# A decoder layer: preparation, exact branch and cross-attention in one program

## The edit

The preparation, the branch and the cross-attention become one program: each engine runs the three parts one after the other, with no common end between them. The buffers of the preparation now lie in those of the cross-attention (`pr`, `outs`, `slots`). The mean, centring, squares and variance of block 1 are done at the end of the first program, and in the preparation each block's are done a block ahead. Sync alone loads the key rows, by head group, between the query stores. GpSimd fills only the half of the value tile that the value rows leave free, in six pieces. The flag is taken ahead of the last value rows and the last block's parts. The last block's fourth reciprocal is taken by ScalarE as exp(-ln).

```diff
 # end of the first program
+                centred(NB + 1)                      # VectorE, ahead of normed(NB - 1)
+                squares(NB + 1)                      # ScalarE, after rms(NB - 1)
+                mean(NB + 1)                         # TensorE
+                out_norm(NB - 1)
                 for t in range(KD):
...
-                out_norm(NB - 1)
                 output(NB - 1)
+                variance(NB + 1)
 # Sync
-            def load_key_parts(engine, r):
-                engine.dma_start(k_op[r * HD:(r + 1) * HD], k_dram[K_PART[r]].rearrange("(h j) n -> j h n", j=HD)[:, :, 0:KEYS]).then_inc(k_row, 16)
+            def load_key_parts(sp, g):
+                heads = slice(4 * g, 4 * g + 4)
+                for r in range(NPR):
+                    sp.dma_start(k_op[r * HD:(r + 1) * HD, heads],
+                                 k_dram[K_PART[r]].rearrange("(h j) n -> j h n", j=HD)[:, heads, 0:KEYS]).then_inc(k_row[g], 16)
...
+                load_key_parts(sp, 0)
+                store(0)
+                load_key_parts(sp, 1)
+                sp.wait_ge(s_qout[0], 16 * 3)
+                sp.wait_ge(s_mout, 16)
+                first_queries(0)
+                first_queries(1)
+                store(1)
+                load_key_parts(sp, 2)
+                first_queries(2)
+                store(2)
+                load_key_parts(sp, 3)
+                first_queries(3)
+                store(3)
 # GpSimd
-                pool.memset(v_pad[:], 1.0).then_inc(v_set, 1)
+                for e in range(2):
+                    for k0, k1 in ((0, 4), (4, 8), (8, KT)):
+                        free = v_pad[:, k0:k1].rearrange("p t (u e j) d -> p (t u) e j d", u=2, e=2)
+                        pool.memset(free[:, :, e, :, HD - HD * e:2 * HD - HD * e], 1.0).then_inc(v_set, 1)
 # TensorE: order of the preparation
-                mean(1)
+                mean(2)
                 values(0)
                 values(1)
+                queries(1)
+                variance(2)
                 lengths(0)
                 values(2)
                 values(3)
-                for b in range(1, NB):
-                    variance(b)
-                    values(3 * b + 1)
-                    values(3 * b + 2)
-                    queries(b)
-                    if b + 1 < NB:
-                        mean(b + 1)
-                    lengths(b)
-                    values(3 * b + 3)
+                mean(3)
+                queries(2)
+                variance(3)
+                lengths(1)
...
+                lengths(3)
+                values(8)
+                values(9)
                 pe.wait_ge(s_bmax, 2)
                 pe.matmul(psum[0:1, 7, 0:1], b_low[:], ones[0:H, 0:1], start=True, stop=True).then_inc(s_few, 1)
+                for kt in range(10, KT):
+                    values(kt)
 # cross-attention: TensorE, ScalarE
+                prepare_tensor(pe)
+                exact_tensor(pe)
+                pe.wait_ge(v_in, 2 * KT)
+                pe.wait_ge(v_set, 6)
                 steps(0, True)
...
+                            if step in (1, 2) and e == 0:
+                                act.wait_ge(s_qp2, NB - 2 + step)
...
+                def last_inverse():
+                    act.wait_ge(s_dn, 4 * NB)
+                    act.activation(rden, rden, ACT.Ln).then_inc(s_lrd, 1)
+                    act.wait_ge(s_lrd, 1)
+                    act.activation(rden, rden, ACT.Exp, scale=-1.0).then_inc(s_rd, 1)
```

More of the change, by code:

```diff
@@ L423, in centred @@
                     own = b % NB
-                    dve.tensor_tensor(cent[:], x_t[:, :, own * BLK:(own + 1) * BLK], psum[:, 3:4, :].to_broadcast([P, KD, BLK]),
+                    if b == NB + 1:
+                        dve.wait_ge(s_xn, NB + 1)
+                    bank = 3 if b <= NB else 4
+                    dve.tensor_tensor(cent[:], x_t[:, :, own * BLK:(own + 1) * BLK], psum[:, bank:bank + 1, :].to_broadcast([P, KD, BLK]),
                                       ALU.subtract).then_inc(s_cent, 1)
@@ L586, in mean @@
                     for k in range(KD):
-                        mm = pe.matmul(psum[:, 3, :], mean_w, x_t[:, k, own * BLK:(own + 1) * BLK], start=k == 0, stop=k == KD - 1)
+                        mm = pe.matmul(psum[:, 3 if b <= NB else 4, :], mean_w, x_t[:, k, own * BLK:(own + 1) * BLK], start=k == 0, stop=k == KD - 1)
                     mm.then_inc(s_mean, 1)
@@ L592, in variance @@
                     for k in range(KD):
-                        mm = pe.matmul(psum[:, 4, :], mean_w, sq[:, k, :], start=k == 0, stop=k == KD - 1)
+                        mm = pe.matmul(psum[:, 4 if b <= NB else 1, :], mean_w, sq[:, k, :], start=k == 0, stop=k == KD - 1)
                     mm.then_inc(s_var, 1)
@@ L807, in decoder_layer @@
         exact = sb("exact", [1, 1], I32)
-        with ExitStack() as st, nc.Block() as block:
-            def sbk(name, shape, dt=F32):
-                return st.enter_context(nc.sbuf_tensor(name, shape, dt))
[L812 to L824, removed]
+        slot_rows = nc.dram_tensor("slot_rows", (P * SPAN, 2), F32, kind="Internal").ap()
@@ new lines, in decoder_layer, with sbb @@
+        xn_rows = nc.dram_tensor("xn_rows", (N + P, D), F32, kind="Internal").ap()
+        y_rows = nc.dram_tensor("y_rows", (N + P, D), F32, kind="Internal").ap()
+        e_int = sb("e_int", [1, TILES], I32)
+        fresh = sb("fresh", [1, TILES], I32)
+        place = sb("place", [1, TILES], I32)
+        with ExitStack() as st:
+            def sbb(name, shape, dt=F32):
+                return st.enter_context(nc.sbuf_tensor(name, shape, dt))
+            pr = sbb("pr", [P, 3, 4, BLK])
+            outs = sbb("outs", [P, 6, BLK])
+            osb = outs[:, 0:2]
+            on = outs[:, 2:4]
+            rden = outs[:, 4, :]
+            slots = sbb("slots", [P, SPAN * 2])
+            sums_row = [[HD] * 32, [0] * 32]
+            GR = KT * 4
+            q_len = pr[0:H, 0]
+            q_sq = pr[:, 1, 0:2]
+            qq_at = [pr[:, 1, 2:4], pr[:, 2, 0:2]]
+            qp = outs[:].rearrange("p s n -> p (s n)").bitcast(BF16).rearrange("p (a n k t) -> p a n k t", a=2, n=3, k=KD)
+            x_bv = slots[:, 0:D]
+            q_bias = sbb("q_bias", [P, KD])
+            shift = sbb("shift", [H, NB, BLK], BF16)
+            b_top = sbb("b_top", [H, NB])
+            b_all = sbb("b_all", [H, 1])
+            b_low = sbb("b_low", [H, 1])
+            vps, v_in, v_set, ld_bv = (sem("k_" + n) for n in ("vps", "v_in", "v_set", "ld_bv"))
+            k_row = [sem("k_row_%d" % g) for g in range(4)]
+            q_mean, q_cent, q_sqd, q_var, q_lnv, q_rstd, q_xn = (sem("q_" + n) for n in ("mean", "cent", "sq", "var", "lnv", "rstd", "xn"))
@@ L828, in decoder_layer, with queries_out, keys_in, prepare_sync @@
             s_qout = [sem("q_qout_%d" % n) for n in range(2)]
-            def load_key_parts(engine, r):
-                engine.dma_start(k_op[r * HD:(r + 1) * HD], k_dram[K_PART[r]].rearrange("(h j) n -> j h n", j=HD)[:, :, 0:KEYS]).then_inc(k_row, 16)
[L833 to L839, removed]
+            def queries_out(engine):
+                engine.wait_ge(s_qout[0], 16 * 3 * (NB // 2))
+                engine.wait_ge(s_qout[1], 16 * 3 * (NB // 2))
+            def load_key_parts(sp, g):
[3 more added lines that the diff above has]
+                                 k_dram[K_PART[r]].rearrange("(h j) n -> j h n", j=HD)[:, heads, 0:KEYS]).then_inc(k_row[g], 16)
+            def keys_in(pe, g):
+                pe.wait_ge(k_row[g], 16 * (NPR + 1 if g == 0 else NPR))
+            def prepare_sync(sp):
+                def store(b):
                     sp.wait_ge(s_qp1, b + 1)
@@ L857, in _, with first_queries @@
-            @block.scalar
-            def _(act):
-                def squares(b):
-                    act.wait_ge(s_cent, b)
-                    if b > 1:
[L862 to L868, removed]
+                def first_queries(g):
+                    load_query_parts(sp, 0, g)
+                    load_query_shifts(sp, 0, g, s_qop[g])
@@ new lines, in prepare_scalar, with deviations @@
+            def prepare_scalar(act):
+                def squares(b):
+                    act.wait_ge(q_cent, b - 1)
+                    if b > 2:
+                        act.wait_ge(q_var, b - 2)
+                    act.activation(sq[:], cent[:], ACT.Square).then_inc(q_sqd, 1)
+                def deviations(b):
+                    if b > 1:
+                        act.wait_ge(q_var, b - 1)
+                    act.activation(lnv[:], psum[:, 1, :], ACT.Ln, bias=eps_ln[:, 0:1]).then_inc(q_lnv, 1)
+                    act.wait_ge(q_lnv, b)
@@ L869, in deviations @@
                     if b > 1:
-                        act.wait_ge(s_xn, b - 1)
-                    act.activation(rstd[:], lnv[:], ACT.Exp, scale=-0.5).then_inc(s_rstd, 1)
+                        act.wait_ge(q_xn, b - 1)
```

(167 more changed lines are left out.)

74 lines of the change are left out of this document (32 added, 42 removed).

## What the kernel has to compute

```python
# x: (1, 2048, 256); ctx: (1, 1601, 256); 16 heads of 16; float32
x = x + attn(layernorm(x))                  # gated linear attention, in chunks
x = x + xattn(layernorm(x), ctx)            # cross-attention
x = x + ffn(layernorm(x))                   # 16 experts, the best 4 of each row

def xattn(query, ctx):
    Q = heads(query @ W_q.T + b_q)
    K = heads(ctx @ W_k.T + b_k)
    V = heads(ctx @ W_v.T + b_v)
    attn = softmax(einsum('bhqd,bhkd->bhqk', Q, K) / sqrt(16))
    return concat(einsum('bhqk,bhkd->bhqd', attn, V)) @ W_o.T + b_o
```

## Baseline

| | |
|---|---|
| time, median of 3 (lowest to highest) | 1344.89 us (1341.12 to 1346.08) |
| the profiled execution: time, span | 1339.67 us, 1338.1 us |
| TensorE products, busy | 1237.4 us (92%) |
| VectorE, ScalarE, GpSimd, busy | 426.1, 668.3, 374.8 us |
| chain that ended last: TensorE's share | 71% |
| preparation and exact branch, from the second program's start to the first scores | 223.3 to 288.2 us |
| cross-attention, first scores to the last head group's product | 288.2 to 696.5 us |

### One profiled run, no edit

The page is one execution under the profiler, slowest core; times in us unless marked ns, Lnnn a source line. Parts: engine busy times, 40 slices in busy tenths (PEclk is TensorE's granted clock), DMA queues, the critical chain, the costliest instruction groups (busy, mean ns, idle before and its releaser), DMA issues.

```text
span 1338.1 us, 29851 instructions
## 1 busy us (share of the span) xinstructions
PE 1237.4 (92%) x10812; PEld 827.6 (62%) x10812; DVE 426.1 (32%) x841; ACT 668.3 (50%) x1216; POOL 374.8 (28%) x397
## 2 busy tenths in 40 slices
PE   7899997859999999999992799999999999999995
PEld 2456554423333333333331699999999999999994
DVE  2787885631322343242343011111111111111111
ACT  3442342349999998998970232332333323333231
POOL 1341331000000140140145333433433334334331
PEclk9999999979999999999996899999999999999998
DMA  6111112930000100110024474657423722526222
GB/s 236 40 47 36 38 34 33 169 117 14 26 14 29 39 16 25 36 24 1 33 85 200 144 239 103 196 156 246 111 35 74 249 38 37 159 53 209 35 36 79
DMA packets 50833, 116.83 MB, mean 87 GB/s; under 512 B 11233, under 2 KB 34353, under 8 KB 43425
## 3 DMA queue, kind: packets, MB, share of 16 engines
q1 hardware_dynamic: 31568, 88.22, 19.7%
q0 software_dynamic: 18368, 24.98, 9.8%
q10 hardware_dynamic: 818, 2.51, 1.2%
HBM read 203.98 MB, written 23.07 MB: 170 GB/s over the span
## 4 chain that ended last, share of the span: by engine, by line
PE 71%; ACT 2%; issue 2%; DVE 1%; POOL 1%; DMA 1%; POOLq 0%; DVEq 0%; ACTq 0%
PE psum L1773 21%; PE psum L1781 20%; PE psum L1660 13%; PE psum L1649 12%; ACT pr L1376 2%; PE psum L1764 1%; POOL slot_rows L1308 1%; PE psum L1674 1%; PE psum L1703 0%; PE psum L1794 0%; PE psum L1694 0%; DMA y_rows<-q_room,idx 0%; PE psum L1681 0%; DVE rden L1415 0%; DMA slots<-slot_rows 0%
## 5 line engine op out<-in xcount | busy, mean ns | idle before, releaser
L1376 ACT ACTIVATE pr<-psum 128x1024 f32<-128x1024 f32 (+1 forms) x416 | 383.2, 1075 | 33.4 <-PE psum L1649 33.4
L1395 ACT ACTIVATE q_room<-psum,arena 128x128 f32<-128x128 f32 x632 | 180.2, 368 | 422.4 <-PE psum L1773 422.4
L1773 PEld LDWEIGHTS psum<-q_room,arena 128*128 128x128 f32 x2528 | 294.5, 192 | 5.7 <-issue 0.8
L1773 PE MATMUL psum<-q_room,arena 128*128 128x128 f32 x2528 | 295.2, 275 | 1.2 <-DVE q_room L1607 1.2
L1781 PE MATMUL psum<-arena,q_room 128*128 128x256 f32 x1264 | 285.7, 379 | 0.0
L1781 PEld LDWEIGHTS psum<-arena,q_room 128*128 128x128 f32 x1264 | 234.1, 190 | 28.6
L1649 PE MATMUL psum<-q_room,arena 97*32 97x512 bf16 (+1 forms) x3264 | 221.0, 381 | 11.2 <-PEq L1044 11.2
L1660 PE MATMUL psum<-pr,v_pad 128*32 128x512 f32 (+1 forms) x1664 | 222.8, 604 | 2.1 <-ACT pr L1376 1.5
L1328 POOL DMA_INDIRECT y_rows<-q_room,idx x79 | 125.5, 1589 | 301.1 <-DVE q_room L1616 258.3
L1649 PEld LDWEIGHTS psum<-q_room,arena 97*32 97x32 bf16 (+1 forms) x3264 | 96.1, 97 | 174.2 <-issue 131.4
L1614 DVE TENSOR_TENSOR yb<-psum,arena 128x256 f32<-128x256 f32 x79 | 33.5, 424 | 251.9 <-PE psum L1781 251.9
(11 more groups left out here) (225 smaller groups left out, 943.0 us busy)
## 6 DMA issues: line engine op xcount, KB each, us to landing
arena<-in_f_w_dram SPq DMA_DIRECT2D x81, 1028.0 KB
arena<-in_f_w_dram SPq DMA_DIRECT2D x81, 1024.0 KB
q_room<-q_parts SPq DMA_DIRECT2D x96, 64.0 KB
ekd<-ek SPq DMA_DIRECT2D x128, 32.0 KB, 1.9
q_parts<-qp SPq DMA_DIRECT2D x12, 256.0 KB, 3.8
k_parts<-kp SPq DMA_DIRECT2D x12, 208.0 KB, 2.3
arena<-k_parts ACTq DMA_DIRECT2D x3, 800.5 KB
arena<-k_parts SPq DMA_DIRECT2D x3, 800.5 KB
```

What stands on the lines that cost most here:

```text
L1376: act.activation(pr[0:rows, step % 3, 2 * e:2 * e + 2, :], psum[0:rows, b:b + 2, :], ACT.Exp).then_inc(s_ex, 1)
L1395: act.activation(hid[:, a, f, :], psum[:, 2 * a + b, (f % 4) * P:(f % 4 + 1) * P], ACT.Gelu, bias=w1[:, a, KD * F + f:KD * F + f + 1]).the ...
L1773: mm = pe.matmul(psum[:, 2 * a + b, (f % 4) * P:(f % 4 + 1) * P], w1[:, a, k * F + f * P:k * F + (f + 1) * P], xgt[:, a, k, :], start=k == ...
```

## A guess before measuring

TensorE's in-order stream was taken to bound the kernel. Scores about 20 us earlier, about 2 us off the last reciprocal, against possible 1 us costs in the first program's tail and routing loads: about 20 us less, 1324 us (1315 to 1333).

## On the chip

The kernel now needs 1.1% less time.

| | before | after |
|---|---|---|
| time, median of 4 (lowest to highest) | 1343.01 us (1340.94 to 1346.08) | 1328.95 us (1326.54 to 1331.03) |
| ratio, 95% interval | | 0.9893 (0.9863 to 0.9923) |
| the profiled execution's span | 1338.1 us | 1326.3 us |
| second program's start to first scores | 223.3 to 288.2: 64.9 us | 225.1 to 263.5: 38.4 us |
| first scores to the end of the attention's last product | 288.2 to 696.5: 408.3 us | 263.5 to 688.7: 425.2 us |

The kernel is 14 us faster. The preparation is 26.5 us shorter and the end of the attention 3.5 us; the attention itself, whose work is unchanged, is 16.9 us longer. The second program began 1.8 us later; over the executions of this study with the changed first program it began between 221.1 and 225.1 us, so a difference of that size between two single executions means nothing. The stretches above are read from their own starts.

What follows compares the result with a forecast made beforehand.

Steps and rivals of the forecast that it cites:

- the 20 us: Whole kernel: scores start at about 268 us, not 288.2, which is 20 us; the sum was also about 20 us less.
- The routing loads: Attention's sixth step: the loads, now behind the last query store while the scores run, may hold TensorE 1 us.
- The preparation: Before the first scores: about 39 us of TensorE's work, about 5 us of waits and 1 us for the flag.
- The fills of the value tile: Preparation: six small fills of half the value tile free VectorE, which stood 5.64 us behind one fill.
- The tail of the first program: End of the first program: block 1's mean and variance, about 1.9 us each, move there; may cost 1 us.
- The last reciprocal: Kernel's end: the 3.36 us reciprocal becomes two ScalarE steps of 0.69 and 0.63 us, about 2 us less.
- The way to slower: Preparation: ring stays at 13 us, the single queue lags 10 us, scores start near 293 us; time 1350 us; slower 0.02.
- the ring: Preparation: normalising a block waits through statistics, ScalarE, VectorE and query product, 13.03 us per block; norms a block ahead open it.

## Afterwards

### Why the prediction was right, and where its terms were off

The median fell from 1343.01 to 1328.95 us; the forecast was 1324 us with a range of 1315 to 1333 us. The way and the range were right, but 14 of the 20 us came, and two large terms were off in opposite directions. That the time fell into the range is in part luck: with the wait in the attention gone, as the forecast nearly had it, the kernel took 1308.1 us, below the range.

**The main cause: 24.7 us of earlier start, 16.9 us given back at one wait.** The score products began at 263.5 us of the profiled execution, not at 288.2. Then, at the attention's sixth step, TensorE stood 15.54 us in front of a product of the routing, whose tables Sync loads behind its last query store, and 1.4 us more went in the low clock behind that wait and in the steps around it. The size of the wait varies: in an execution with the same order on Sync, and only the last reciprocal changed, it was 17.53 us. With the four table loads alone moved to the front of Sync's program the wait was gone, the attention took 407.2 us instead of 425.2, and the kernel 1308.1 us. With TensorE held back until all stores had landed, the scores began 25 us later after the program's start, and the kernel took 1334.1 us, only 5.1 us more: so little of the earlier start had been kept.

**The routing loads, "1 us at the sixth step".** This is the term that failed. The forecast saw that the loads now stood behind the last store while the scores run, and put the wait at 1 us without a sum for when that store would land. The last shift took 10.5 us to land. The DMA engines had been full from 243.4 us on, and the tables, which wait for that landing, were issued only 4 us sooner after the program's start than before the change (60.6 us against 64.8). Issuing the tables ahead of that landing, with nothing else moved, left a wait of 9.8 us and 1325.2 us: what is left is the backlog in the queue, and 3.8 us is the round of waiting for the landing.

The size of the wait comes from both sides. The forecast had the scores start 45 us after the program's start; with the 11.1 us from there to the routing product, and 1 us of waiting, that product would have begun at about 57 us. TensorE was ready for it at 49.5 us, because the preparation was shorter than forecast, and the product began at 65.0 us. So of the 15.5 us the forecast had 1; about 6.4 us are an earlier start that could not be used, and about 8.2 us are tables that came later than the forecast had them. The rows of the kernel before give 57.8 x 0.76 + 7.05 x 0.77, about 49 us of full transfers; with the round of 3.8 us that is still less than 57 us, so this sum alone would not have shown the wait. In the changed kernel the same 9.9 MB took 55 us of full engines, and while Sync waited for the first shift the engines lay nearly idle for 3.4 us (a share of 0.04). What made the transfers 6 us longer stays open.

**The preparation, "39 us of TensorE plus 5 us of waits and 1 us".** The mechanism was right. With the norms a block ahead the query products follow each other at 10.6 and 8.9 us instead of 13.03, and TensorE is busy 37.1 of 38.4 us. Both terms were over-estimated: TensorE's own work came to 37.1 us, not 39, and the waits with the flag to 1.2 us, not 6. One product shows most of the first difference: the sum of squares of block 0 (`lengths`) took 3.57 us behind a wait of 4.39 us before, and takes 1.89 us without a wait now. So the scores began 24.7 us earlier, not 20.

**The fills of the value tile.** The direction was right: VectorE's first instruction took 0.17 us, where it took 5.64 us beside one fill of 5.64 us. It now ends before the first small fill begins (225.63 us), so this instruction is not seen beside a small fill; a 1.23 us instruction that runs while GpSimd fills takes its usual 1.23 us. What the forecast did not price is what hung on it: before the change ScalarE's first step waited for that instruction until 228.97 us, and the 4.39 us wait of TensorE followed from it. The Trainium skill's page "SBUF — State Buffer", section "SBUF: two separate sides", says that VectorE in some of its modes and GpSimd take a shared pair of ports in turn, for a whole instruction; the 5.64 us of both instructions before the change agree.

**The tail of the first program, "may cost 1 us".** It cost nothing in the two profiled executions: from the last product of the last chunk to the second program's start it took 12.9 us before (210.4 to 223.3 us) and 12.6 us after (212.5 to 225.1 us). The added products of about 3.9 us lie where TensorE had waited 2.70 us for the output norm and 1.07 us at the program's end; these waits are now nothing and 0.34 us.

**The last reciprocal, "about 2 us".** Under-sized: 3.5 us. Two steps of 0.64 us replace 3.36 us, about 2 us, and the output product behind takes 2.00 us instead of 3.44, because TensorE waited 0.78 us and not 2.85 for it and kept a granted clock of 1.00 instead of 0.57. With the reciprocal alone put back, the clock fell to 0.54 and the product took 3.55 us.

**The way to slower, the ring staying at 13 us with the queue lagging.** The ring did not stay. The queue did lag, but not ahead of the scores: what it held up were the tables. With all key rows issued first, the queue held up the preparation as well (the scores began at 282.2 us), and the time was 1330.2 us.

What stays open: how the 26.5 us of the preparation divide between the norms a block ahead, the small fills and the merged programs; none was tried alone. With TensorE held until the last landing the first scores came 63.8 us after the program's start, against 64.9 before the change, so without the merged programs the other two would probably bring little. Nor was the other cure tried, to move the routing product to a later step of TensorE's order.

### What to carry to other kernels

When a stage is made shorter for the compute engines, add up the transfers that it used to hide: what hangs on their end does not come sooner with the products. Small loads that depend on nothing go to the front of a queue, above all when an in-order engine meets them in the middle of its main work: four loads of 128 KB in all cost 18 us of the attention here. And an early start is worth what the next wait leaves of it, so follow the chain past the point where the gain is made.

### What the runs showed of the hardware that was not expected

A wait is paid twice on TensorE. In the changed kernel, after 15.5 us without products, the granted clock was 0.50, the lower level of 1.2 GHz, for the next 5 us, and a group of score products took 1.90 instead of 1.05 us; in the kernel before, after 2.85 us of waiting, one output product ran at a granted clock of 0.57 and took 3.44 us; after 0.78 us of waiting it took 2.00 us at 1.00.

Behind a backlog the issuing itself took longer. With all key rows issued first, the three stores behind them took 11.61 us to issue on Sync, against 1.63 us in the changed kernel. That the queue was full would explain it; no run shows it.

The first program, ahead of everything compared here, ended up to 4 us apart from execution to execution (second program's start at 221.1 to 225.1 us), while the preparation, up to the first scores, took 38.35, 38.34 and 38.34 us in three kernels that share it. A stretch that TensorE's own work fills could be compared to a tenth of a microsecond where whole times could not; what hangs on transfers could not, for with the same order on Sync the last shift landed up to 3 us apart.
